# TensorE takes the low passes of a split group after the high passes of the next one

**Trace summary.** How to read it: one execution, slowest core, us unless ns; L and a number is a source line. 1 busy time by engine, 2 the same in 40 slices (tenths; PEclk the granted TensorE clock), 3 DMA queues, 4 the chain that set the end, 5 groups by cost and what they waited for, 6 DMA issues and landing times.

```text
span 2450.1 us, 32788 instructions
## 1 busy us (share of the span) xinstructions
PE 2354.8 (96%) x8000; PEld 1498.7 (61%) x8000; DVE 2285.2 (93%) x2306; ACT 1345.9 (55%) x1598; POOL 2001.8 (82%) x1284
## 2 busy tenths in 40 slices
PE   1699999999999999999999999999999999999999
PEld 0366666666666666666666666666666666666655
DVE  2699999999999999999999999999999999999983
ACT  2355555555555555555555555555555555555552
POOL 3688888888888888888888888888888888888640
PEclk9899999999999999999999999999999999999999
DMA  8877778778778777877777788787777877877710
GB/s 176 166 210 220 178 207 220 203 186 219 220 175 220 210 198 191 219 220 174 218 214 197 192 216 220 174 219 216 195 194 216 218 175 210 226 188 201 205 56 1
DMA packets 403699, 475.43 MB, mean 194 GB/s; under 512 B 171393, under 2 KB 180609, under 8 KB 403409
## 3 DMA queue, kind: packets, MB, share of 16 engines
q1 hardware_dynamic: 304338, 310.69, 51.8%
q10 hardware_dynamic: 78864, 159.39, 20.6%
q0 software_dynamic: 20480, 5.15, 1.8%
HBM read 465.41 MB, written 9.71 MB: 194 GB/s over the span
## 4 chain that ended last, share of the span: by engine, by line
POOL 64%; issue 22%; PE 9%; DMA 2%; POOLq 1%; SPq 1%; ACT 1%; DVE 0%; DVEq 0%; ACTq 0%
POOL low L510 45%; POOL rows L480 19%; PE z L681 6%; DMA xb<-x_rows 1%; POOL index L469 1%; SPq L386 0%; DMA x_rows<-rows 0%; DMA rows<-table,index 0%; POOLq L322 0%; PE x L759 0%; ACT high L832 0%; DVE prod_pool L565 0%; PE z L778 0%; PE prod_dve L759 0%; PE z L780 0%
## 5 line engine op out<-in xcount | busy, mean ns | idle before, releaser
L510 POOL TENSOR_TENSOR low<-prod_pool,high 128x1024 fp32r<-128x1024 f32 (+1 forms) x576 | 1376.1, 2389 | 252.8 <-ACT high L832 243.6
L681 PE MATMUL z<-prod_whole,w_whole 128*128 128x512 f32 (+2 forms) x2304 | 1077.7, 594 | 53.5 <-DVE prod_whole L565 53.5
L681 PE MATMUL z<-high,w_high 128*128 128x512 f32 (+1 forms) x1856 | 940.0, 506 | 15.5 <-ACT high L832 15.4
L832 ACT ACTIVATE high<-prod_pool 128x1024 fp32r<-128x1024 f32 (+1 forms) x576 | 609.7, 1059 | 401.5 <-DVE prod_pool L565 380.9
L681 PE MATMUL z<-high,w_low 128*128 128x512 f32 (+1 forms) x1856 | 733.9, 395 | 0.0
L480 POOL DMA_INDIRECT rows<-table,index x640 | 611.4, 955 | 114.5 <-issue 89.2
L832 ACT ACTIVATE high<-prod_dve 128x1024 fp32r<-128x1024 f32 (+2 forms) x448 | 377.7, 843 | 561.9 <-DVE prod_dve L565 547.8
L681 PEld LDWEIGHTS z<-prod_whole,w_whole 128*128 128x128 f32 (+2 forms) x2304 | 437.1, 190 | 407.1 <-issue 361.5
L565 DVE TENSOR_TENSOR prod_whole<-xh,x 128x1024 f32<-128x1024 f32 (+1 forms) x512 | 583.3, 1150 | 50.7 <-ACT x L810 35.5
L565 DVE TENSOR_TENSOR prod_pool<-xh,x 128x1024 f32<-128x1024 f32 x512 | 621.7, 1214 | 3.9 <-POOL low L510 3.9
L681 PE MATMUL z<-low,w_high 128*128 128x512 f32 (+1 forms) x1728 | 557.0, 401 | 22.7 <-POOL low L510 22.7
(11 more groups left out here) (59 smaller groups left out, 405.1 us busy)
## 6 DMA issues: line engine op xcount, KB each, us to landing
xh<-x_rows SPq DMA_DIRECT2D x63, 2560.0 KB
xh<-x_rows ACTq DMA_DIRECT2D x63, 2432.0 KB
xb<-x_rows SPq DMA_DIRECT2D x128, 546.0 KB
xb<-x_rows SPq DMA_DIRECT2D x64, 468.0 KB
xa<-x_rows SPq DMA_DIRECT2D x192, 78.0 KB
rows<-table,index POOLq DMA_INDIRECT x640
xh<-x_rows SPq DMA_DIRECT2D x64, 128.0 KB
x_rows<-rows SPq DMA_DIRECT2D x256, 20.0 KB
```

Of the source, the lines that this page charges most:

```text
L510: pool.tensor_tensor(low[0:g.rows, g.split_slot, 0:n, :], prod_pool[0:g.rows, g.slot, 0:n, :], high[0:g.rows, g.split_slot, 0:n, :].bitcas ...
L681: return pe.matmul(z[stage][:, :], weights[0:g.rows, table[stage, g.tiles[i]], :], src[0:g.rows, i, :], start=g.begins_layer and first, st ...
L832: act.activation(high[0:g.rows, g.split_slot, 0:n, :], src[0:g.rows, 0:n, :], ACT.Copy).then_inc(high_ready, 1)
```

**Timings so far.**

- median of 3 runs: 2449.73 us (2449.11 to 2450.12)
- the profiled execution, its own time: 2451.98 us
- span in the trace: 2450.1 us
- mean granted TensorE clock: 0.994
- TensorE busy: 2354.8 us (96%)
- VectorE busy: 2285.2 us (93%)
- GpSimd busy: 2001.8 us (82%)
- ScalarE busy: 1345.9 us (55%)
- mean of one low-part operation of GpSimd (128x1024): 2389 ns
- mean of one product of VectorE (128x1024): 1150 to 1214 ns

**Reference program.**

```python
e = stack([tbl_f[ids[:, f]] for f in range(39)], axis=1)      # 2048 x 39 x 16
x0 = xk = e
for idx, (W, b) in enumerate([(w0, b0), (w1, b1), (w2, b2)]): # 128 outputs each
    z = relu(einsum('bhd,bkd,hks->bsd', x0, xk, W) + b[None, :, None])
    if idx != 2:
        xk = z[:, :64, :]            # feeds the next layer
        direct.append(z[:, 64:, :])
    else:
        direct.append(z)
z = sum(concatenate(direct, axis=1), axis=-1)                 # 2048 x 256
h = concatenate([z, dense_ctx], axis=1)                       # 2048 x 272
h = maximum(h @ W_top1 + b_top1, 0)
h = maximum(h @ W_top2 + b_top2, 0)
y = h @ W_top3
```

**Modification.** TensorE no longer finishes a split group before it goes on. It keeps the low passes of a split group back (`behind`), goes through any whole groups, makes the high passes of the next split group, and then makes the low passes kept back. They also come out before a half group (the group with the odd last field, whose low part stands in the same tile) and before the stage's last group. So at most one group's low passes are outstanding. Because groups now finish in another order than they are numbered in, each gets `used`, its place in the order in which they finish, and the waits on `products_used` go by it. Groups, kinds, slots and the orders of the other engines are as before.

```diff
--- before.py
+++ after.py
@@ -103,6 +103,8 @@
         self.half = stage > 0 and first == HALF_TILE
         self.rows = 128 if stage else (LAST0 if first == T0 - 1 else JT * F)
         self.split = self.kind != WHOLE
+
+        self.used = None
         self.n = counts["all"]
         self.k = counts["split"]
         self.of_kind = counts[self.kind]
@@ -119,6 +121,21 @@
             users["split", self.split_slot] = self
 
 
+def in_order_of_use(groups):
+
+    behind = None
+    for g in groups:
+        late = g.split and not g.half
+        if behind and (late or g.half or g.ends_layer):
+            yield behind
+            behind = None
+        if late and not g.ends_layer:
+            behind = g
+        else:
+            yield g
+    assert not behind
+
+
 def plan():
 
 
@@ -127,8 +144,13 @@
     order = [(0, 0)]
     for c in range(CHUNKS):
         order += [(1, c)] + [(0, c + 1)] * (c + 1 < CHUNKS) + [(2, c)]
-    return {(stage, c): [Group(stage, c, g, counts, users) for g in range(len(GROUPS[stage]))]
-            for stage, c in order}
+    stages = {}
+    for stage, c in order:
+        begun = counts["all"]
+        stages[stage, c] = [Group(stage, c, g, counts, users) for g in range(len(GROUPS[stage]))]
+        for i, g in enumerate(in_order_of_use(stages[stage, c])):
+            g.used = begun + i + 1
+    return stages
 
 
 PLAN = plan()
...
@@ -550,7 +572,7 @@
                     if g.kind == WHOLE:
                         into = prod_whole[:, g.slot, :, :]
                         if g.before:
-                            wait_count(dve, products_used, c, g, g.before.n + 1, "all")
+                            wait_count(dve, products_used, c, g, g.before.used, "all")
                     elif g.kind == BY_POOL:
                         into = prod_pool[:, g.slot, :, :]
 
@@ -676,40 +698,56 @@
                 if not (c.known and c.n == 0):
 
                     pe.wait_ge(relu_done[stage], (1 if stage == 2 else 3) * c.n)
+                def mm(g, weights, table, src, i, first=False, last=False):
+                    return pe.matmul(
+                        z[stage][:, :], weights[0:g.rows, table[stage, g.tiles[i]], :],
+                        src[0:g.rows, i, :], start=g.begins_layer and first,
+                        stop=g.ends_layer and last)
+
+                def whole_passes(g):
+                    wait_count(pe, products_ready, c, g, g.n + 1, "all")
+                    last = len(g.tiles) - 1
+                    for i in range(last + 1):
+                        done = mm(g, w_whole, WHOLE_TILE, prod_whole[:, g.slot, :, :], i, i == 0, i == last)
+                    done.then_inc(products_used, 1)
+
+                def half_passes(g):
+
+                    wait_count(pe, low_by_dve, c, g, g.of_kind + 1, BY_DVE)
+                    both = high[:, g.split_slot, :, :]
+                    mm(g, w_high, SPLIT_TILE, both, 0, True)
+                    mm(g, w_low, SPLIT_TILE, both, 0, last=True).then_inc(products_used, 1)
+
+                def high_passes(g):
+                    wait_count(pe, high_ready, c, g, g.k + 1, "split")
+                    for i in range(len(g.tiles)):
+                        mm(g, w_high, SPLIT_TILE, high[:, g.split_slot, :, :], i, i == 0)
+                        mm(g, w_low, SPLIT_TILE, high[:, g.split_slot, :, :], i)
+
+                def low_passes(g):
+                    made = low_by_pool if g.kind == BY_POOL else low_by_dve
+                    wait_count(pe, made, c, g, g.of_kind + 1, g.kind)
+                    last = len(g.tiles) - 1
+                    for i in range(last + 1):
+                        done = mm(g, w_high, SPLIT_TILE, low[:, g.split_slot, :, :], i, last=i == last)
+                    done.then_inc(products_used, 1)
+
+                behind = None
                 for g in groups(stage, c):
-                    def mm(weights, table, src, i, first=False, last=False):
-                        return pe.matmul(
-                            z[stage][:, :], weights[0:g.rows, table[stage, g.tiles[i]], :],
-                            src[0:g.rows, i, :], start=g.begins_layer and first,
-                            stop=g.ends_layer and last)
-
-                    every = range(len(g.tiles))
-                    made = low_by_pool if g.kind == BY_POOL else low_by_dve
+                    late = g.split and not g.half
+                    if late:
+                        high_passes(g)
+                    if behind and (late or g.half or g.ends_layer):
+                        low_passes(behind)
+                        behind = None
                     if g.kind == WHOLE:
-
-                        wait_count(pe, products_ready, c, g, g.n + 1, "all")
-                        src = prod_whole[:, g.slot, :, :]
-                        for i in every:
-                            done = mm(w_whole, WHOLE_TILE, src, i, i == 0, i == every[-1])
+                        whole_passes(g)
                     elif g.half:
-
-                        wait_count(pe, made, c, g, g.of_kind + 1, g.kind)
-                        both = high[:, g.split_slot, :, :]
-                        mm(w_high, SPLIT_TILE, both, 0, True)
-                        done = mm(w_low, SPLIT_TILE, both, 0, last=True)
+                        half_passes(g)
+                    elif g.ends_layer:
+                        low_passes(g)
                     else:
-
-                        wait_count(pe, high_ready, c, g, g.k + 1, "split")
-                        highs = high[:, g.split_slot, :, :]
-                        lows = low[:, g.split_slot, :, :]
-                        for i in every:
-                            mm(w_high, SPLIT_TILE, highs, i, i == 0)
-                            mm(w_low, SPLIT_TILE, highs, i)
-
-                        wait_count(pe, made, c, g, g.of_kind + 1, g.kind)
-                        for i in every:
-                            done = mm(w_high, SPLIT_TILE, lows, i, last=i == every[-1])
-                    done.then_inc(products_used, 1)
+                        behind = g
 
             def chunk(c):
                 contract(1, c)
@@ -791,7 +829,7 @@
             def layer_out(stage, c):
 
                 end = groups(stage, c)[-1]
-                wait_count(act, products_used, c, end, end.n + 1, "all")
+                wait_count(act, products_used, c, end, end.used, "all")
                 begun = c.known and c.n == 0
                 if stage == 2:
                     if not begun:
@@ -826,7 +864,7 @@
 
                 wait_count(act, products_ready, c, g, g.n + 1, "all")
                 if g.split_before:
-                    wait_count(act, products_used, c, g, g.split_before.n + 1, "all")
+                    wait_count(act, products_used, c, g, g.split_before.used, "all")
                 n = len(g.tiles)
                 src = prod_pool[:, g.slot, :, :] if g.kind == BY_POOL else prod_dve_v
                 act.activation(high[0:g.rows, g.split_slot, 0:n, :], src[0:g.rows, 0:n, :],
```

More of the change, by code:

```diff
@@ L255, in tower @@
         LAST_SPLITS = [g for g in PLAN[2, CHUNKS - 1] if g.split]
-        WT2_FREE = 1 + max(g.n for g in LAST_SPLITS if SPLIT_TILE[2, g.tiles[0]] < wt2_end)
-        INPUTS_FREE = 1 + max(g.n for g in LAST_SPLITS
-                              if g.split_slot == 0 or SPLIT_TILE[2, g.tiles[0]] < ctx_end)
+        WT2_FREE = max(g.used for g in LAST_SPLITS if SPLIT_TILE[2, g.tiles[0]] < wt2_end)
+        INPUTS_FREE = max(g.used for g in LAST_SPLITS
+                          if g.split_slot == 0 or SPLIT_TILE[2, g.tiles[0]] < ctx_end)
         z = [bank(f"z{i}") for i in range(3)]
```

**After the run.** The edit hardly moved the run time (-0.26%).

The changed kernel takes 2443.58 us (2442.05 to 2445.07, 11 runs) against 2450.12 us for the kernel before (2448.57 to 2451.75, 11 runs): ratio 0.9974, 95% interval 0.9964 to 0.9983. That is 6.5 us faster, where 21 us were forecast. The profiled execution took 2442.36 us, its span is 2440.5 us.

The account below looks back on a forecast made before the run. VectorE was taken to set the pace, with TensorE nearly as full. Closing VectorE's gap was to save 0.28 to 0.39 us over some 62 chunks, 17 to 24 us, taken as 21: 2429 us, range 2421 to 2444.

Parts of the forecast that it names:

- TensorE's stand at tiles 11 and 12 of stage 1: Shortly before stage 1's end TensorE waits 0.70 us for GpSimd's low part; stage 1 would end up to 0.7 us sooner.
- VectorE's gap: VectorE's only idle time per chunk, 0.39 us ahead of stage 2's first product, waiting for stage 1's ReLU; predicted to go.
- TensorE's own load as a lower bound of 35.46 us: TensorE, idle 0.28 us of each 35.74 us chunk, was said to allow a gain of only 0.28 us.
- The least-gain case: TensorE, almost full, meets new short waits elsewhere, low passes ahead of a stage's last group included; only part of the gap closes.
- The slow end of the forecast: The upper end of the predicted range of 2421 to 2444 us.
- Later release of the split slots: `high` and `low` free one group later, ScalarE's rounding waits, VectorE's buffer is held: 0.2 us a chunk more, about 2462 us.

**Why the forecast had the right sign and three times the size.**

The main cause of the measured outcome: the change freed TensorE's end of stage 1 by 0.46 us a chunk, but the ReLU that VectorE waits for could move only 0.11 us, because ScalarE makes one more rounding ahead of it, that of stage 0's second split group. Before, this rounding ended at 34.11 us of the chunk and the ReLU started at 34.32, when TensorE was done; now the rounding ends at 34.19 and the ReLU starts right behind it, at 34.21. With this rounding 0.42 us shorter the changed kernel took 2422.6 us in place of 2443.6; the same shortening in the kernel before took 2449.5 us, no change, since there TensorE's end came later than the rounding's.

- **TensorE's stand at tiles 11 and 12 of stage 1 goes: right.** Before, it stood 0.55 us there in a mean chunk, and now the whole group behind fills the time. Keeping back the low passes of this one group, and of no other, took 2439.4 us, so all of the gain comes from there.
- **VectorE's gap goes, so the gain is 0.28 to 0.39 us a chunk: wrong, and this is the step that failed.** The forecast took the whole gap ahead of the first product of stage 2 for TensorE's doing. The row of the ReLU said otherwise already in the kernel before: its wait for TensorE is 0.17 us in the chunk around 1213 us (9.7 us over 46 chunks, 0.21 us each), behind a rounding that had just ended at 1213.53. That 0.2 us was all that an earlier end of TensorE could give. With the low passes of tiles 11 and 12 alone kept back the chunk fell from 35.77 to 35.58 us, which is 0.19; with all kept back it fell by 0.11, to 35.66. The Trainium skill, "PSUM — Partial Sum Buffer", section "Engine vs sequencer instructions", says that ScalarE's queue is strictly first in, first out; the trace agrees, as the ReLU starts 0.02 us behind a rounding that it does not need.
- **TensorE's own load as a lower bound of 35.46 us: wrong.** It was read from 892.88 us busy of 900. With no pass removed and VectorE's gap closed (by the shorter rounding), the chunk took 35.32 us. With three passes of TensorE a chunk left out, the changed kernel took 2441.3 us, and TensorE just waited more for GpSimd (81.8 us in place of 36.0 over 1800 us). The Trainium skill, "Perfetto Trace Analysis", section "Identifying the Most-Contended Engine", warns that the busy share of matmuls is no good measure of TensorE's headroom; here the trace agrees.
- **The least-gain case, new short waits of TensorE ahead of a stage's last group: seen, but not the cause.** 0.42 us of the 0.55 came back as a wait for the low part of the last split group of stage 2. It is spent ahead of stage 1, and TensorE still ends stage 1 0.46 us sooner relative to VectorE. The slow end of the forecast, 2444 us, stood for this case; that the measured 2443.6 us lies just inside it, for another cause, is luck.
- **Later release of the split slots: named as the way to a slower end, and it is real, but small.** Forecast at 0.2 us a chunk through VectorE's product buffer, it works through ScalarE's ReLU of stage 2 instead. Together with a second effect it takes 4.2 us (2443.6 against 2439.4 us with the low passes of tiles 11 and 12 alone kept back). Every second chunk is 0.14 to 0.15 us longer, 0.08 us in the mean. About half is the slot: the rounding of tiles 11 and 12 waits 1.3 us for the slot of tiles 3 and 4, the ReLU of stage 2 ends late, and VectorE's sum starts 0.06 us later; with tiles 3 and 4 finished at once, those chunks fell from 35.73 to 35.66 us. The other half, 0.08 us, goes with an extra register instruction ahead of the rounding of tiles 7 and 8. The trace has some eight more of them on ScalarE in every two chunks than before (1312 against 1107 from 400 to 2200 us); that this is because the counts to wait for no longer stand in the order of the groups is argued, not shown. That rounding starts 20.06 us into the chunk where the trace has a register instruction just ahead of it and 19.98 where it has none. The changed kernel has one there in both kinds of chunks, the kernel before and the one with the low passes of tiles 11 and 12 alone kept back only in every second; no run took this instruction away alone, so its price is read from this comparison only.

The sum as it should have been: 0.21 us (the ReLU's own wait for TensorE), less 0.08 of such slips (the mean over both kinds of chunk), is 0.13 us a chunk, 8 us over 62; measured were 6.5.

**What to carry to other kernels.**

A wait for B that itself waits for A is worth no more than B's own wait for A. Before a gap is credited to the engine at the far end, read the row of the operation in between: if that engine was busy with something else just before, only its idle time can be won, here 0.2 of 0.43 us. And where one group stands in the way, move that group alone: keeping back the low passes of every split group cost 4.2 us more than keeping back those of one, and gained nothing elsewhere.

**What the runs showed beside this.**

- A short gap of VectorE costs more than it shows. Back to back, its 128x1024 products start 1.13 to 1.14 us apart though each is shown as 1.21 to 1.22 us long, so they overlap by some 0.08 us. With the rounding ahead of the ReLU made shorter, closing a shown gap of 0.25 us gave 0.34 us (35.66 to 35.32 us a chunk).
- A releaser named in the list of waits may have cost nothing. "ACT high <- PE z" (ScalarE's rounding waits for TensorE to free a slot) appears with 65.9 us in the changed kernel and 68.2 us with tiles 3 and 4 of stage 1 finished at once, though the latter lacks the one wait of 1.3 us that was found to delay VectorE; the others replace waits of the same length for a product of VectorE.
- With the ReLU of stage 1 put ahead of stage 0's second rounding, that rounding started 3 us later, at a spot where GpSimd has 1.6 us of idle time, and the chunk grew by 2.4 us (35.66 to 38.08), not by the 1 us or so that counting GpSimd's slack had given: TensorE stood 1.7 and 1.2 us for that group, and VectorE then waited for slots and ReLUs.
